# Third layer of a four-layer graph network: adjacency in f16, node values in two scaled f16 parts, and folded weights

**Trace summary.** One profiled execution on the slowest core, in us unless ns is written; L12 is line 12 of the kernel. 1 busy time (PEld: TensorE's weight loads), 2 busy tenths in 40 slices (PEclk: granted clock), 3 DMA queues, 4 the chain that ended last, 5 costly groups with the idle time before them and its releaser, 6 DMA issues. The chain is left out here.

```text
span 3543.1 us, 57594 instructions
## 1 busy us (share of the span) xinstructions
PE 2926.4 (83%) x14872; PEld 1511.5 (43%) x14872; DVE 2493.4 (70%) x4145; ACT 2372.7 (67%) x2979; POOL 1970.4 (56%) x1040
## 2 busy tenths in 40 slices
PE   8884666666685799999999999999987869994995
PEld 5561111111143455555555555555544534442553
DVE  1346999999726688888888888888868971015566
ACT  1235888888723888888888888888866750002675
POOL 0005999999701677777777777777750010002565
PEclk9666999999855899999999999999999989996998
DMA  3104778777601899999999999999980010000000
GB/s 119 33 19 119 209 208 210 207 208 209 177 0 15 143 181 183 183 183 183 183 183 184 183 183 183 183 183 183 183 146 1 0 50 0 0 0 16 7 3 25
DMA packets 1141564, 431.18 MB, mean 122 GB/s; under 512 B 1104192, under 2 KB 1105280, under 8 KB 1140864
## 3 DMA queue, kind: packets, MB, share of 16 engines
q1 hardware_dynamic: 1141504, 430.44, 57.4%
HBM read 155.54 MB, written 4.19 MB: 45 GB/s over the span
## 5 line engine op out<-in xcount | busy, mean ns | idle before, releaser
L1192 POOL TENSOR_TENSOR Ln<-Z,Hn 128x1024 f16<-128x1024 f32 x512 | 1093.3, 2135 | 351.4 <-ACT Hn L1352 348.0
L1401 DVE CUSTOM_DVE_ANT_0 Z<-psS,neg 128x1024 f32<-128x1024 f32 x512 | 625.2, 1221 | 170.6 <-PE psS L1237 144.9
L1342 ACT ACTIVATE Z<-Z,nb,TS 128x1024 f32<-128x1024 f32 x512 | 630.7, 1232 | 130.1 <-DVE nb L1411 129.0
L713 POOL TENSOR_TENSOR X<-elu,cc 128x1024 f32<-128x1024 f32 x256 | 610.2, 2437 | 40.3 <-DVE elu L775 17.8
L1352 ACT ACTIVATE Hn<-Z 128x1024 f16<-128x1024 f32 x512 | 541.2, 1057 | 53.3 <-ACT Z L1342 39.3
L1237 PE MATMUL psS<-XT,GT 128*128 (+1 forms) x2048 | 528.6, 381 | 4.2 <-DVE mx L1401 1.5
L1253 PE MATMUL psAtt<-EH,XP 128*128 128x512 f16 x1024 | 391.4, 382 | 64.9 <-DMA EL<-Ln 62.3
L1254 PE MATMUL psAtt<-EL,XP 128*128 128x512 f16 x1024 | 390.6, 381 | 0.0
L730 PE MATMUL psB<-BS,SEL 128*128 (+1 forms) x512 | 162.5, 401 | 235.4 <-DVE v L767 217.6
L796 ACT ACTIVATE elu<-v,aggP 128x1024 f32<-128x1024 f32 x256 | 294.1, 1149 | 90.0 <-DVE v L767 83.7
L767 DVE SCALAR_TENSOR_TENSOR v<-hT,aggP,psB 128x1024 f32<-128x1024 f32 x256 | 325.5, 1272 | 25.4 <-PE psB L730 25.2
(11 more groups left out here) (298 smaller groups left out, 5150.3 us busy)
## 6 DMA issues: line engine op xcount, KB each, us to landing
cc<-coef_rows SPq DMA_DIRECT2D x512, 256.0 KB, 4.1
adjT<-in_adjT SPq DMA_DIRECT2D x2, 4096.0 KB, 20.2
EH<-Hn SPq DMA_TRANSPOSE x512, 3.3
EL<-Ln SPq DMA_TRANSPOSE x512, 3.3
adjn<-in_adj SPq DMA_DIRECT2D x8, 512.0 KB, 3.7
xTi<-in_xT SPq DMA_DIRECT2D x4, 512.0 KB, 8.1
xT_batch<-in_xT SPq DMA_DIRECT2D x8, 256.0 KB, 3.6
coef_rows<-cT SPq DMA_DIRECT2D x8, 256.0 KB, 2.9
```

The lines of the kernel that those rows point to most:

```text
L713: pool.tensor_tensor(out=y[:, k, :], in0=el[:, k, :], in1=cc[:, k, :], op=ALU.mult)\
L1192: pool.tensor_tensor(out=Ln[:, r, :], in0=Z[:, r, :], in1=Hn[:, r, :], op=ALU.subtract)\
L1342: act.activation(Z[:, r, :], Z[:, r, :], ACT.Exp, bias=nb[:, r:r + 1], scale=TS[q][:, 0:1], accum_out=rs[q][:, t:t + 1]).then_inc(S["exps" ...
L1401: dve.tensor_tensor_reduce(out=Z[:, r, :], in0=psS[t % 2][:, :], in1=neg[:, t, :], scale=1.0, scalar=LOWEST, op0=ALU.add, op1=ALU.max, acc ...
```

**Starting point.**

| | before |
|---|---|
| median of 3 runs (range) | 3543.52 us (3536.0 to 3545.92) |
| the profiled execution's own time | 3544.89 us |
| span of its profile | 3543.1 us |
| mean granted TensorE clock | 0.913 of full speed |
| busy, share of the span | PE 83%, DVE 70%, ACT 67%, POOL 56% |
| adjacency of the third layer: load issued, first instruction of the layer | 2908.8 us, 2924.5 us |
| first product of `psE`, last product of `psN` | 2933.2 us, end 3197.2 us |
| last instruction of the layer ends | 3204.1 us |
| PE busy in 3000 to 3100 us, granted clock there | 95.2 of 100 us, 0.98 |
| DVE, ACT busy in the same stretch | 9.7 us, 9.6 us |
| products of `psI` in the first layer: first, end of the last copy of their results | 37.1 us, 95.3 us |

**Task.**

```python
def _L2_gnn_ref(causal_vars, adj_matrix, intervention_value, W1, b1, W2, b2, intervention_idx):
    MAX_STEPS = 3
    v = causal_vars.at[:, intervention_idx].set(intervention_value)
    for _ in range(MAX_STEPS):
        effects = jnp.einsum('nm,bmd->bnd', adj_matrix, v)
        h = jnp.concatenate([v, effects], axis=-1)
        h = jax.nn.relu(jnp.einsum('bnk,dk->bnd', h, W1) + b1)
        v = jnp.einsum('bnk,dk->bnd', h, W2) + b2
    return v
...
x = _layernorm(x + _L0_gnn_ref(x, ..., adj, ...))
x = _layernorm(x + _L1_gnn_ref(x, adj, ...))
x = _layernorm(x + _L2_gnn_ref(x, adj, L2_gnn_intervention_value, L2_gnn_W1, L2_gnn_b1, L2_gnn_W2, L2_gnn_b2, 0))
x = _layernorm(x + _L3_gnn_ref(x, adj, L3_gnn_W, L3_gnn_a))
```

**Patch.** The first layer also casts the transposed adjacency to f16 on GpSimd and stores it in a DRAM tensor; the third layer loads that one. For each pair and step VectorE finds the greatest absolute value of each partition of `V`, TensorE sums these over the partitions with a product by ones, and VectorE makes a power of two and its reciprocal from the sum. ScalarE writes the scaled `V` as f16 (`VH`), VectorE the remainder as f16 (`VL`), and `psE` is the sum of both by the f16 adjacency; the scale is taken out in the copy to `EF`. From the second step on, the first half of `update` takes the relu output `HT` of the step before, by a weight `W12` that is `W2` folded into `W1a`, with a folded bias; the product `psT` and `VT` are gone. The loop over steps is written out, the four pairs follow each other without a halt between steps, and `X` is added pair by pair.

```diff
@@ -550,6 +550,7 @@
         Wi = m.sb("Wi", [D, D])
         Y = m.sb("Yi", [P, NT, B, D])
         adj = m.sb("adjn", [P, 2, N])
+        adjH = m.sb("adjH", [P, NT, N], F16)
         deg = m.sb("deg", [P, NT])
         rdeg = m.sb("rdeg", [P, NT])
         psY = [m.ps(f"psY{i}", [P, NT, D]) for i in range(2)]
@@ -559,6 +560,7 @@
         adjT_loaded = m.sem("adjT_loaded")
         y_ps, y_ready, ind_ps, ind_ready = (m.sem("ind_" + k) for k in ("y_ps", "y", "ps", "ready"))
         deg_part, deg_ready = m.sem("deg_part"), m.sem("deg_ready")
+        adj_cast, adj_stored = m.sem("adj_cast"), m.sem("adj_stored")
         with nc.Block() as block:
 
             @block.sync
@@ -572,6 +574,15 @@
                     if t >= 2:
                         sp.wait_ge(deg_part, 2 * t - 2)
                     sp.dma_start(adj[:, t % 2, :], w["adj"][:, t, :]).then_inc(adj_loaded[t % 2], 16)
+                sp.wait_ge(adj_cast, NT)
+                sp.dma_start(w["adjT16"].rearrange("p (t n) -> p t n", n=N), adjH[:, :, :]).then_inc(adj_stored, 16)
+                sp.wait_ge(adj_stored, 16)
+
+            @block.gpsimd
+            def _(pool):
+                pool.wait_ge(adjT_loaded, 16)
+                for t in range(NT):
+                    pool.tensor_copy(adjH[:, t, :], adjT[:, t, :]).then_inc(adj_cast, 1)
 
             @block.vector
             def _(dve):
@@ -1858,132 +1869,257 @@
 
 
 def layer2_weights(m, w):
-    o = {k: m.sb(k, shape) for k, shape in (("adjT2", [P, NT, N]), ("W1a", [P, P]), ("W1b", [P, P]), ("W2b", [P, P]),
+    o = {k: m.sb(k, shape) for k, shape in (("W1a", [P, P]), ("W1b", [P, P]), ("W2b", [P, P]), ("W2n", [P, P]),
                                             ("b1", [P, 1]), ("b2", [P, 1]), ("b2r", [P, 2, D]), ("iv", [1, B, D]))}
+    o["adj16"] = m.sb("adj16", [P, NT, N], F16)
     pairs = [(o["iv"][:, b, :], w["iv"]) for b in range(B)]
     for k in range(2):
         blk = slice(k * D, k * D + D)
         pairs += [(o["W1a"][blk, blk], w["W1T"][0:D, :]), (o["W1b"][blk, blk], w["W1T"][D:2 * D, :]),
...
-    return o, pairs + [(o["adjT2"][:, :, :], w["adjT"])]
+                  (o["W2b"][blk, blk], w["W2T"]), (o["W2n"][blk, blk], w["W2"]), (o["b1"][blk, :], w["b1"]),
+                  (o["b2"][blk, :], w["b2"]), (o["b2r"][:, k, :], w["b2row"].partition_broadcast(P))]
+    return o, pairs + [(o["adj16"][:, :, :], w["adjT16"].rearrange("p (t n) -> p t n", n=N))]
 
 
 def layer2(nc, w, c, X):
 
     STEPS, PAIRS = 3, B // 2
+    LAST = PAIRS * (STEPS - 1)
+    ALL = PAIRS * STEPS
     with ExitStack() as ctx:
         m = Mem(nc, ctx)
         o = w["l2"]
-        adjT, b1, b2, b2r = o["adjT2"], o["b1"], o["b2"], o["b2r"]
...
+        adj16, b1, b2, b2r = o["adj16"], o["b1"], o["b2"], o["b2r"]
+        W1a, W1b, W2, W2n = o["W1a"], o["W1b"], o["W2b"], o["W2n"]
+        W12 = m.sb("W12", [P, P])
+        b12 = m.sb("b12", [P, 1])
+        ones = m.sb("ones2", [P, P])
         V = m.sb("V", [P, NT, B, D])
-        VT = m.sb("VT", [P, PAIRS, N])
+        VH = m.sb("VH", [P, PAIRS, NT, P], F16)
+        VL = m.sb("VL", [P, PAIRS, NT, P], F16)
+        HT = m.sb("HT", [P, PAIRS, N])
         EF = m.sb("EF", [P, N])
-        HT = m.sb("HT", [P, N])
-        psE, psH, psT, psN = (m.ps(k, [P, N]) for k in ("psE2", "psH2", "psT2", "psN2"))
...
+        peak = m.sb("peak2", [P, PAIRS])
+        bound = m.sb("bound2", [P, PAIRS, 2])
+        sc = m.sb("sc2", [P, PAIRS])
+        unsc = m.sb("unsc2", [P, PAIRS])
+        psE, psH, psN = (m.ps(k, [P, N]) for k in ("psE2", "psH2", "psN2"))
+        psC = [m.ps(f"psC2{q}", [P, P]) for q in range(2)]
+        S = {k: m.sem("l2_" + k) for k in (
+            "zeroed", "copied", "started", "peak", "c_ps", "bound", "pow2", "unsc", "sc", "hi", "lo", "w_ps", "w12", "b12",
+            "vt_ps", "vt", "eff_ps", "eff", "h_ps", "h", "v_ps", "v", "x")}
+
+        def both(p):
+            return slice(2 * p, 2 * p + 2)
+
         with nc.Block() as block:
 
             @block.gpsimd
             def _(pool):
...
+                for n, k in enumerate((W1a, W1b, W2, W2n)):
+                    pool.memset(k[0:D, D:P], 0.0).then_inc(S["zeroed"], 1)
+                    pool.wait_ge(S["zeroed"], 2 * n + 1)
+                    pool.memset(k[D:P, 0:D], 0.0).then_inc(S["zeroed"], 1)
+                    pool.wait_ge(S["zeroed"], 2 * n + 2)
+                pool.memset(ones[:, :], 1.0).then_inc(S["zeroed"], 1)
+                pool.wait_ge(S["zeroed"], 9)
 
             @block.vector
             def _(dve):
...
-                with dve.Fori(0, STEPS) as s:
...
-                        dve.tensor_scalar(out=VT[:, p, :], in0=psT[:, :], scalar1=b2[:, 0:1], scalar2=None, op0=ALU.add)\
...
-                dve.tensor_tensor(out=X[:, :, :, :].rearrange("p t b f -> p (t b f)"),
-                                  in0=X[:, :, :, :].rearrange("p t b f -> p (t b f)"),
...
+                def start(p):
+                    dve.tensor_copy(V[:, :, both(p), :], X[:, :, both(p), :]).then_inc(S["copied"], 1)
+                    dve.wait_ge(S["copied"], p + 1)
+                    dve.tensor_copy(V[0:1, 0, both(p), :], o["iv"][:, both(p), :]).then_inc(S["started"], 1)
+                    dve.wait_ge(S["started"], p + 1)
+
+                def find_peak(p):
+                    dve.tensor_reduce(out=peak[:, p:p + 1], in_=V[:, :, both(p), :], axis=AX.XYZ, op=ALU.max,
+                                      apply_absolute_value=True).then_inc(S["peak"], 1)
+
+                def find_scale(n):
+                    p = n % PAIRS
+                    dve.wait_ge(S["c_ps"], n + 1)
+                    dve.tensor_scalar(out=bound[:, p, 0:1], in0=psC[n % 2][:, 0:1], scalar1=2.0 ** -40, scalar2=None,
+                                      op0=ALU.max).then_inc(S["bound"], 1)
+                    dve.wait_ge(S["bound"], n + 1)
+                    dve.tensor_scalar(out=bound[:, p, 1:2].bitcast(I32), in0=bound[:, p, 0:1].bitcast(I32),
+                                      scalar1=0x7F800000, scalar2=None, op0=ALU.bitwise_and).then_inc(S["pow2"], 1)
+                    dve.wait_ge(S["pow2"], n + 1)
+                    dve.tensor_scalar(out=unsc[:, p:p + 1], in0=bound[:, p, 1:2], scalar1=2.0 ** -14, scalar2=None,
+                                      op0=ALU.mult).then_inc(S["unsc"], 1)
+                    dve.wait_ge(S["unsc"], n + 1)
+                    dve.reciprocal(sc[:, p:p + 1], unsc[:, p:p + 1]).then_inc(S["sc"], 1)
+
+                def low(n):
+                    p = n % PAIRS
+                    dve.wait_ge(S["hi"], n + 1)
+                    dve.scalar_tensor_tensor(out=VL[:, p, :, :].rearrange("p t (b f) -> p t b f", f=D),
+                                             in0=V[:, :, both(p), :], scalar=sc[:, p:p + 1],
+                                             in1=VH[:, p, :, :].rearrange("p t (b f) -> p t b f", f=D),
+                                             op0=ALU.mult, op1=ALU.subtract).then_inc(S["lo"], 1)
+
+                def add_bias(i):
+                    p = i % PAIRS
+                    dve.wait_ge(S["v_ps"], i + 1)
+                    dve.tensor_tensor(out=V[:, :, both(p), :].rearrange("p t b f -> p t (b f)"),
+                                      in0=psN[:, :].rearrange("p (t c) -> p t c", c=P),
+                                      in1=b2r[:, :, :].rearrange("p b f -> p (b f)").unsqueeze(1)
+                                      .broadcast_to([P, NT, P]), op=ALU.add).then_inc(S["v"], 1)
+                    dve.wait_ge(S["v"], i + 1)
+
+                def add_x(p):
+                    dve.tensor_tensor(out=X[:, :, both(p), :], in0=X[:, :, both(p), :], in1=V[:, :, both(p), :],
+                                      op=ALU.add).then_inc(S["x"], 1)
+
+                for p in range(2):
+                    start(p)
+                    find_peak(p)
+                find_scale(0)
+                low(0)
+                start(2)
+                find_peak(2)
+                find_scale(1)
+                low(1)
+                start(3)
+                find_peak(3)
+                dve.wait_ge(S["w_ps"], 1)
+                dve.tensor_copy(W12[:, :], psE[:, 0:P]).then_inc(S["w12"], 1)
+                dve.tensor_tensor(out=b12[:, :], in0=psE[:, P:P + 1], in1=b1[:, :], op=ALU.add).then_inc(S["b12"], 1)
+                for n in (2, 3):
+                    find_scale(n)
+                    low(n)
+                for i in range(ALL):
+                    add_bias(i)
+                    if i < LAST:
+                        find_peak(i % PAIRS)
+                        find_scale(i + PAIRS)
+                        low(i + PAIRS)
+                    else:
+                        add_x(i % PAIRS)
+                dve.wait_ge(S["x"], PAIRS)
 
             @block.tensor
             def _(pe):
...
+                def turn(p):
+                    pe.wait_ge(S["started"], p + 1)
+                    if p >= 2:
```

(211 more changed lines are left out.)

**Estimate beforehand.** The prediction took TensorE to bound the third layer and summed -98 - 13 - 4.5 - 6 + 9 + 3 + 1 = -108.5 us, giving 3435 us, range 3415 to 3455.

**Outcome.** The kernel now needs 3.2% less time.

The changed kernel takes 3429.82 us (median of 4 runs, 3427.94 to 3431.64), the kernel before 3544.72 us: 114.9 us less, ratio 0.968, 95% interval 0.9663 to 0.9698. The predicted time was 3435 us with a range of 3415 to 3455.

The account below looks back on a forecast made before the run.

Parts of the forecast that it names:

- twelve turns: Third layer, TensorE: f16 products and the dropped psT product save 8.2 us for each of 12 pairs, 98 in all.
- halts and waits between steps: Third layer, step borders: without the halt and with the W1 product ahead of the wait for EF, about 13 us less.
- tail of the layer: End of the third layer: the last addition of 4.42 us shrinks to one pair's; 4.5 us less with the VT pass.
- load of the adjacency: Start of the third layer: the load of half the bytes ends about 6 us sooner.
- later first effects: Start of the third layer: peaks, scales and folded weights stand before the first effects, which begin about 9 us later.
- lower clock at the start: Start of the third layer: TensorE may do part of the first effects at the lower clock, 3 us more.
- first layer: First layer: cast and store hide behind the products of psI but may disturb VectorE, 1 us more.
- The chain beside it: Third layer turns: peak, scale, high and low parts, made three pairs ahead, fit beside TensorE's turn of some 12.5 us.
- The way to a slower kernel: Third layer: effects at half clock, 0.43 us each, and some 6 us of chain exposed in 12 turns; near 3590 us; slower 0.02.

**Why the forecast held, and what its terms missed.**

The change made the kernel 114.9 us faster (3544.72 to 3429.82 us), because TensorE bounds the third layer and its turn, a pair in a step, fell from 20.67 to 12.26 us. The main cause is the f16 effects product: with the effects put back into f32, and the scaling chain gone with them, the turn is 18.95 us and the kernel takes 3503.99 us, 74.2 us more. With the folded weights undone as well the turn is 20.67 us and the time 3528.25 us, 24.3 more; the remaining 16.7 us to the kernel before (3544.97 us beside these runs) are the halts between steps and the long last addition, which in the profiles, whose spans differ by 15.4 us, are 14.4 and 3.2 us, less 2.5 for a longer start and load. Each kernel of this ladder undoes one part more, so each share holds for that order.

The forecast named this bound and this order of shares. Its terms against the two profiles, whose spans differ by 113.2 us:

| term | forecast | measured | how |
|---|---|---|---|
| twelve turns | -98 | -100.9 | 12 x (20.67 - 12.26) |
| halts and waits between steps | -13 | -14.4 | (264.05 - 12 x 20.67) - (150.72 - 12 x 12.26 - 2.0) |
| tail of the layer | -4.5 | -4.4 | 2.52 - 6.90 |
| load of the adjacency | -6 | -4.2 | 21.35 - 25.58 |
| later first effects | +9 | +9.6 | 18.14 - 8.54 |
| lower clock at the start | +3 | +2.0 | 8.94 - 6.90 |
| first layer | +1 | +0.4 | 94.98 - 94.56 |
| the rest of the kernel | 0 | -1.3 | -2.7 ahead of the layer, +1.4 behind it |

- **The turn.** The forecast took 7.0 us for the 32 f16 products and 0.3 for the sum of the peaks; they took 6.90 and 0.14. The rate read from another layer's dense f16 stretch, 0.216 us from start to start, held exactly, and the kept products (1.78 us into psN, 3.44 into psH) did not move.
- **The chain beside it.** The forecast had the peak, scale and two parts hidden. With a fixed scale in their place the turn is 12.12 instead of 12.26 us: only the small product into psC was in the way in the turns. The forecast had the chain made three pairs ahead; it ends 3.5 us into a pair's f16 products, two turns before its own, which is enough. This hiding rests on the order. With the halts between steps put back the kernel takes 3450.24 us, 20.4 us more, for two halts.
- **The load was mis-sized.** Half the bytes did shorten the time from its issue to the layer's first copy, from 15.8 to 10.3 us. But the load is issued behind two more small weight loads, 11.05 instead of 9.77 us after the normalization begins, so 4.2 us came back, not 6.
- **The start had the right size for a reason that failed.** The forecast said that peaks, scales and folded weights stand ahead of the first effects and cost 9 us. The time was 9.6 us, but taking peaks and scales away did not shorten the start (18.96 us from the first copy to the first effects, against 18.14). Without the peaks VectorE waited 6.71 us for the first high part, which stood on ScalarE behind two other copies. Moving the copies of the third and fourth pair ahead of the first low part did shorten it: 11.61 us, with the first effects at full speed, and 3420.36 us in all, in one run. So 8.6 of the 11.6 us that the start cost (later first effects and lower clock) were the order of VectorE's instructions, in which TensorE waited for copies that could have been made at once. The folded weight's copy was moved in the same run, so the two moves were not told apart.
- **The way to a slower kernel.** The forecast's strongest one needed f16 products at half the clock and the chain exposed in all turns. The first was seen only in the first effects, which took 8.94 us instead of 6.90 after a start in which TensorE was busy for 8.2 of 18.2 us; from the second group on the granted clock was 1.00.
- **The first layer.** The new work was felt there but cost nothing: VectorE's mask pass (adjacency to bf16) took 1.31, 1.07 and 1.11 us instead of 0.69 while GpSimd cast, and the reciprocals of the degrees came at 50.3 instead of 48.4 us, the last mask pass having waited 1.94 us for its load. TensorE's products went on, and the last copy of their results started 0.4 us later, which is under the spread between profiles of the same code (93.82 to 95.12 us). The Trainium skill, page "SBUF — State Buffer", section "SBUF: two separate sides", says that VectorE and GpSimd share one pair of ports under an exclusive lock, which on VectorE's side only certain instructions take. This trace agrees that they hold each other up: the fourth mask pass, begun at 35.66 us after the cast had ended at 35.31, took 0.69 us again, while the sums beside the cast kept 1.20 us. That it is a lock and not a shared rate is not shown here.
- **The rest of the kernel** carries the last 1.3 us of the difference, and no run accounts for them: the normalization ahead of the layer began at 2892.6 to 2897.4 us in the six profiles that share the changed first layer, and at 2899.1 us in the one profile of the kernel before. That spread is larger than the 2.7 us in the table, and whether any of them belongs to the change is open.

**What to carry to other kernels.**

Where TensorE bounds a stage, count its products by the distance between starts in a dense stretch of the same kernel. Two f16 products in place of one f32 product are worth having if the splitting can be done turns ahead on engines that are nearly idle. A halt that lets the chain come to the surface takes part of the gain: 20.4 us here for two, of a kernel that even so stayed 94.7 us under the one before. After such a change look at the start of the stage: work for later items that was put behind the first item's long chain on the same engine can hold up everything, and here removing the chain's cheap parts did not help where reordering did.

**What was not expected of the hardware.**

A short wait of TensorE was paid twice here, as idle time and as slower products behind it, and the second part was not the same for the same wait. In the kernel with the halts put back, the same idle times of 1.09, 2.69 and 3.33 us stood at both borders, yet the effects behind them took 8.25 us at one and 9.77 at the other, against 6.90 in a dense stretch. The first f16 products behind the wait came 0.43 us apart instead of 0.216, which is the lower of the two clock levels, 1.2 GHz instead of 2.4. The granted clock was 0.83 in the first of these groups and 0.73 in the second. With f32 effects, where TensorE had worked without a break for 6.5 us before them, the first group of 32 records took 13.74 us, at a granted clock of 1.00.
